# Attention scores as packed fp32 matmuls of 32-row groups, in place of stacked bf16 parts

**Profile.** One profiled execution on the slowest core, in us unless ns is written; L12 is line 12 of the kernel. 1 busy time (PEld: TensorE's weight loads), 2 busy tenths in 40 slices (PEclk: granted clock), 3 DMA queues, 4 the chain that ended last, 5 costly groups with the idle time before them and its releaser, 6 DMA issues.

```text
span 105.1 us, 2133 instructions; the slowest of 8 cores (100.7 to 105.1 us)
## 1 busy us (share of the span) xinstructions
PE 78.4 (75%) x766; PEld 57.6 (55%) x766; DVE 57.8 (55%) x217; ACT 46.2 (44%) x98; POOL 32.7 (31%) x86
## 2 busy tenths in 40 slices
PE   3979376990000469708999999999999999789980
PEld 3968164860000322107439776767687888488740
DVE  0420496860000499922566679899780509795921
ACT  6940058680000001004404877957988683416240
POOL 6610208479100002033602254563734024402000
PEclk9999999998555555555555699999999999999998
DMA  1999500999999999950000000000000100000111
GB/s 47 175 238 265 214 12 16 147 101 106 111 119 109 113 101 111 119 60 0 0 4 0 6 2 3 9 4 0 1 7 0 51 6 0 6 0 0 50 50 50
DMA packets 5224, 6.35 MB, mean 60 GB/s; under 512 B 734, under 2 KB 4446, under 8 KB 5214
## 3 DMA queue, kind: packets, MB, share of 16 engines
q1 hardware_dynamic: 5214, 6.22, 40.0%
HBM read 2.50 MB, written 0.52 MB: 29 GB/s over the span
## 4 chain that ended last, share of the span: by engine, by line
PE 53%; DMA 27%; DVE 8%; ACT 4%; SPq 2%; issue 2%; POOL 1%
DMA stack<-parts 13%; PE exp_bank L430 11%; PE pv_bank L448 10%; DMA x_sb<-x 8%; PE max_bank L397 8%; DMA stack<-max_rows 5%; PE turn_bank L329 4%; DVE masked_scores L664 3%; PE max_bank L400 2%; PE front_bank L513 2%; PE front_bank L497 2%; PE back_bank L505 2%; PE front_bank L480 2%; ACT parts L541 2%; PE back_bank L329 1%
## 5 line engine op out<-in xcount | busy, mean ns | idle before, releaser
L664 DVE CUSTOM_DVE_ANT_0 masked_scores<-max_bank,causal 128x128 bf16<-128x128 f32 (+3 forms) x64 | 28.4, 488 | 21.2 <-PE max_bank L400 19.6
L557 ACT ACTIVATE probs<-exp_bank 128x512 f32<-128x512 f32 x40 | 22.5, 595 | 14.0 <-PE exp_bank L430 13.7
L430 PE MATMUL exp_bank<-stack 99*128 99x128 bf16 x160 | 16.1, 238 | 3.4 <-DMA stack<-max_rows 3.4
L397 PE MATMUL max_bank<-stack 96*128 96x256 bf16 (+1 forms) x48 | 16.3, 390 | 1.3 <-DVE neg_max L664 1.0
L430 PEld LDWEIGHTS exp_bank<-stack 99*128 99x128 bf16 x160 | 12.3, 108 | 7.3 <-DMA stack<-max_rows 3.8
L400 PE MATMUL max_bank<-stack 96*128 96x128 bf16 x32 | 6.8, 300 | 12.4 <-DMA stack<-parts 11.6
L786 POOL TENSOR_SCALAR_AFFINE_SELECT probs<-probs 128x512 f32<-128x512 f32 x16 | 10.2, 645 | 16.0 <-ACT probs L557 15.9
L448 PE MATMUL pv_bank<-probs,values 128*32 128x128 f32 x288 | 11.9, 293 | 0.0
L400 PEld LDWEIGHTS max_bank<-stack 96*128 96x128 bf16 x32 | 3.5, 132 | 13.4 <-DMA stack<-parts 12.0
L551 ACT ACTIVATE max_rows<-turn_bank 12x128 bf16<-12x128 bf16 (+2 forms) x8 | 2.1, 259 | 18.1 <-PE turn_bank L329 18.1
L774 POOL CAST max_parts<-neg_max 128x4 bf16<-128x4 f32 (+2 forms) x8 | 1.5, 190 | 25.7 <-DVE neg_max L664 25.7
(11 more groups left out here) (119 smaller groups left out, 124.2 us busy)
## 6 DMA issues: line engine op xcount, KB each, us to landing
stack<-parts SPq DMA_DIRECT2D x12, 256.0 KB, 14.6
wmix_sb<-w_mix SPq DMA_DIRECT2D x1, 768.0 KB, 9.9
x_sb<-x SPq DMA_DIRECT2D x2, 256.0 KB, 5.8
wqk_sb<-w_qk SPq DMA_DIRECT2D x1, 512.0 KB, 5.9
out<-out_sb SPq DMA_DIRECT2D x4, 128.0 KB, 1.7
wproj_sb<-w_proj SPq DMA_DIRECT2D x1, 256.0 KB, 8.9
wv_sb<-w_v SPq DMA_DIRECT2D x1, 256.0 KB, 9.0
bproj_sb<-b_proj SPq DMA_DIRECT2D x1, 128.0 KB, 8.8
```

The costliest lines, as they stand in the source:

```text
L397: mm = pe.matmul(ps[:, e * w:e * w + halves * HS].rearrange("p (f k) -> p f k", f=halves), tokens_of(0, h, KROWS, t), keys_of_halves(h, KR ...
L430: mm = pe.matmul(exp_bank[n % 2][:, tile(b)], tokens_of(1, h, MROWS, kt), tokens_of(0, h, MROWS, t), start=True, stop=True)
L557: act.activation(probs[:, t % 2, c * S:(c + 1) * S], exp_bank[(EXP_BASE[t] + c) % 2][:], ACT.Exp, scale=SCALE)\
L664: dve.tensor_tensor_reduce(masked_scores[:, done % 4, 0:w], max_bank[n % 2][:, e * w:(e + 1) * w], causal[:, S - w:S], -1.0, -NEVER, ALU.a ...
```

**Old kernel.**

| what | value |
|---|---|
| time before, median of 3 | 111.69 us (105.28 to 112.13) |
| span of the profiled execution, slowest core | 105.1 us (cores 100.7 to 105.1) |
| time of the fastest run, beside it | 105.28 us |
| PE busy | 78.4 us (75%), 766 instructions |
| DVE busy | 57.8 us (55%), 217 instructions |
| ACT busy | 46.2 us (44%), 98 instructions |
| POOL busy | 32.7 us (31%), 86 instructions |
| chain that ended last | PE 53%, DMA 27%, DVE 8%, ACT 4% |

**Computes.**

```python
qkv = layernorm(x) @ c_attn_w + c_attn_b
q, k, v = split(qkv); each to [B, 16, 512, 16]
scores = einsum('bhqd,bhkd->bhqk', q, k) / sqrt(16)
attn = softmax(where(causal, scores, finfo.min))
# heads 0, 1, 2: probabilities of one third of the keys times 1.6, rows normalised again
x = x + (einsum('bhqk,bhkd->bhqd', attn, v) as [B, S, 256]) @ c_proj_w + c_proj_b
y = layernorm(x); y_prev = y shifted by one token
r = sigmoid((mu_r*y + (1-mu_r)*y_prev) @ W_r.T)
k = (mu_k*y + (1-mu_k)*y_prev) @ W_k.T
x = x + r * (square(relu(k)) @ W_v.T)
```

**Change tried.** The parts, the stack and all its DMAs go. Queries and keys stay fp32 in `qk`, each with its 16 dimensions in a row group of 32 partitions: the weights are laid out so that a 128-row tile of the projection holds eight heads, two in each row group of 32. Each bank of the projection is read twice (`e` = 0, 1), each time with the rows of the other head multiplied by zero, by VectorE (8 times) and ScalarE (8 times). In the zeroed rows of the keys, one row gets the bias 1; the queries are zero there. A score is then a fp32 matmul over 32 rows, and the matmuls of two to four PSUM fills, whose heads lie in different row groups, are issued in turns (a "burst", written with `|` in the order). The negated maxima are written into the column of `neg_max` that the row of ones has, transposed in fp32, and one addition on VectorE puts them into the queries. Maximum and exp fills share five banks in a ring. The orders of all engines, the other banks' use and the order of the input DMAs change with this. The diff is cut to its core (bodies that are only removed are left out, as are the old orders; the kernel above has them):

```diff
 PE_STEPS = """
+    warm0.0-9 hT0 warm1.0-2 hT1 qk0.2 qk0.3 qk0.0 qk0.1 v0 max1.4|max1.1|max0.3 qk1.3 qk1.0 qk1.1 max1.6|max0.1 max1.0|max0.2 qk1.2
+    max1.2|max1.3|max0.0 v1 turn0.0 max2.4|max2.7 max2.1|max2.8 turn1.0 bv0 max2.0|max1.7|exp1.2 max2.14|exp0.1
+    max2.10|max1.5|exp0.0 max3.11|exp0.2 turn1.1 max3.0|exp0.3 max3.6|max2.9|exp1.0 max2.5|max3.3 pv0.0
+    max2.13|max2.2|max2.3 pv0.1 max3.2|exp1.1 turn2.0 max2.6|max3.1|exp1.3 max2.11|max2.12 turn2.1 pv0.2
+    max3.4|max2.15|exp1.5 exp1.6|exp1.4 pv0.3 turn2.3 max3.9|exp2.0|exp1.7 exp2.1|exp2.3 turn2.2 pv1.0 heads0.0
+    pv1.1 max3.7|max3.5|exp2.2|exp2.8 pv1.2 attnT0 pv1.3 max3.15|exp2.6|exp2.4 turn3.0 proj0 turn3.1
+    max3.12|exp2.10|exp2.9|exp2.7 heads1.0 max3.10|exp3.0|exp2.5 pv2.0 max3.8|max3.13|exp2.11|exp3.2 pv2.1
+    exp3.1|exp3.3 max3.14|exp3.7|exp3.5 attnT1 pv2.2 turn3.2 pv2.3 exp3.10|exp3.9|exp3.8 exp3.4|exp3.6 turn3.3 proj1
+    heads2.0 exp3.14|exp3.11|exp3.12 exp3.15|exp3.13 pv3.0 attnT2 pv3.1 yT0 proj2 yT1 pv3.2 pv3.3 heads3.0 heads3.1
+    k1 yT2 attnT3 k0 proj3 r0 w0 r1 k2 yT3 r2 w1 k3 r3 w2 w3"""
...
-SP_STEPS = """
-    stack0.0-1 stack0.3-4 stack0.2 stack0.5 stack1.0-1 stack1.3-4 stack1.2 stack1.5 rows0.0 rows1.0 rows2.0-1
-    rows3.0-3 store0 store1 store2 store3"""
...
 def steps(text):
     for word in text.split():
-        kind_tile, _, indices = word.partition(".")
-        first, _, last = indices.partition("-")
-        for c in range(int(first or 0), int(last or first or 0) + 1):
-            yield kind_tile[:-1], int(kind_tile[-1]), c
+        yield [step for one in word.split("|") for step in pieces_of(one)]
+def pieces_of(word):
+    kind_tile, _, indices = word.partition(".")
+    first, _, last = indices.partition("-")
+    for c in range(int(first or 0), int(last or first or 0) + 1):
+        yield kind_tile[:-1], int(kind_tile[-1]), c
...
-    SLOTS = [(0, 0), (0, 1), (0, 2), (1, 0), (1, 1), (2, 0)]
-    KROWS = HD * len(SLOTS)
-    MROWS = KROWS + PARTS
...
+    MAX_HEADS = [4, 2, 1, 1]
+    MAX_FILLS = [H // m for m in MAX_HEADS]
+    EXP_FILLS = [H * (t + 1) // NT for t in range(NT)]
+    TURNS = [1, 2, 4, 4]
-    TURNS = [1, 1, 2, 4]
+    RING = 5
...
-        qk32 = sb("qk32", [P, HALVES, NQK, HS])
-        parts = sb("parts", [P, HALVES, 2 * PARTS, NF, HS], BF16)
-        stack = sb("stack", [MROWS, HALVES, HPF, 2, NF, HS], BF16)
+        qk = sb("qk", [P, SIDES, NF, 2, S])
+        qk_by_group = qk[:].rearrange("p s i e n -> p s (i e) n")
...
-        neg_max = sb("neg_max", [P, NT, H])
-        max_rest = sb("max_rest", [P, NT, H])
-        max_parts = sb("max_parts", [P, NT, PARTS * H], BF16)
-        max_rows = sb("max_rows", [PARTS * H, len(turns), P], BF16)
+        neg_max = sb("neg_max", [P, NT, NG, P])
...
-        max_bank = [bank(f"max_bank{i}") for i in range(2)]
...
+        ring = [bank(f"ring{n}") for n in range(RING)]
+        pv_bank, turn_bank, wide_bank = bank("pv_bank"), bank("turn_bank"), bank("wide_bank")
+        hT_bank = [ring[0], ring[1]]
+        qk_bank = [wide_bank, turn_bank, pv_bank, ring[RING - 1]]
+        v_bank = [ring[3], wide_bank]
+        last_wide, last_side, last_pv = ring[0], ring[1], ring[2]
...
+        def row_group(j):
+            return slice(j * VW, (j + 1) * VW)
+        def max_groups(t, c):
+            n = MAX_HEADS[t]
+            return range(c // GH * n, c // GH * n + n)
+        def exp_blocks(t, c):
+            return [divmod(c // GH * NT + b, t + 1) for b in range(NT)]
+        def turn_groups(t, r):
+            n = NG // TURNS[t]
+            return range(r * n, r * n + n)
...
+        def ring_of(step):
+            return ring[fills.index(step) % RING]
...
-            sp.dma_start(x_sb[:, 0:TPH], x[half(0)].rearrange("(n p) d -> p n d", p=P)).then_inc(x_loaded[0], 16)
+            for f in range(HALVES):
+                sp.dma_start(x_sb[:, f * TPH:(f + 1) * TPH], x[half(f)].rearrange("(n p) d -> p n d", p=P))\
+                    .then_inc(x_loaded[f], 16)
             sp.dma_start(wqk_sb[:], w_qk).then_inc(wqk_loaded, 16)
             sp.dma_start(columns_sb[:], columns).then_inc(columns_loaded, 16)
-            sp.dma_start(x_sb[:, TPH:NT], x[half(1)].rearrange("(n p) d -> p n d", p=P)).then_inc(x_loaded[1], 16)
+            sp.dma_start(wv_sb[:], w_v).then_inc(wv_loaded, 16)
             sp.dma_start(wproj_sb[:], w_proj).then_inc(wproj_loaded, 16)
             sp.dma_start(bproj_sb[:], b_proj[None, :].broadcast_to([P, D])).then_inc(bproj_loaded, 16)
-            sp.dma_start(wv_sb[:], w_v).then_inc(wv_loaded, 16)
             sp.dma_start(wmix_sb[:], w_mix).then_inc(wmix_loaded, 16)
-                if step == "stack":
...
-                if step == "rows":
...
-                if step == "store":
...
+            for t in range(NT):
+                sp.wait_ge(out_ready, on_dve["out", t, 0])
+                sp.dma_start(out[tile(t)], out_sb[:, t]).then_inc(stored, 16)
...
+            def ring_free(step):
+                n = fills.index(step)
+                if n >= RING:
+                    kind, t, c = fills[n - RING]
+                    if kind == "max":
+                        pe.wait_ge(max_ready, heads_through(t, c))
+                    else:
+                        pe.wait_ge(exp_done, on_act["exp", t, c])
+                elif n < 2:
+                    pe.wait_ge(hT_ready, NF * on_act["hT", n, 0])
+                elif ring[n] is v_bank[0]:
+                    pe.wait_ge(v_read, on_act["v", 0, 0])
+                elif ring[n] is qk_bank[3]:
+                    qk_bank_read(pe, HALVES - 1, 3)
...
+            def scores(t, c, n):
+                j, w, ps = c % GH, (t + 1) * P, ring_of(("max", t, c))
+                if n == 0:
+                    for g in max_groups(t, c):
+                        qk_ready(pe, t // TPH, 0, g)
+                        for f in range(t // TPH + 1):
+                            qk_ready(pe, f, 1, g)
+                    ring_free(("max", t, c))
+                g = max_groups(t, c)[n]
+                return pe.matmul(ps[:, n * w:(n + 1) * w], qk_by_group[row_group(j), 0, g, tile(t)],
+                                 qk_by_group[row_group(j), 1, g, 0:w], start=True, stop=True)
+            def shifted_scores(t, c, n):
+                j, ps = c % GH, ring_of(("exp", t, c))
+                if n == 0:
+                    for r in range(TURNS[t]):
+                        if any(g in turn_groups(t, r) for g, kt in exp_blocks(t, c)):
+                            pe.wait_ge(shifted, on_dve["add", t, r])
+                    ring_free(("exp", t, c))
+                g, kt = exp_blocks(t, c)[n]
+                return pe.matmul(ps[:, tile(n)], qk_by_group[row_group(j), 1, g, tile(kt)],
+                                 qk_by_group[row_group(j), 0, g, tile(t)], start=True, stop=True)
             pe.wait_ge(ident_ready, 1)
-            for step, t, c in pe_steps:
+            for burst in pe_bursts:
+                for n in range(NT):
+                    for step, t, c in burst:
+                        if step == "max" and n < MAX_HEADS[t]:
+                            mm = scores(t, c, n)
+                            if n == MAX_HEADS[t] - 1:
+                                mm.then_inc(max_ps, 1)
+                        if step == "exp":
+                            mm = shifted_scores(t, c, n)
+                            if n == NT - 1:
+                                mm.then_inc(exp_ps, 1)
+                step, t, c = burst[0]
...
-                if step == "max":
...
                 if step == "turn":
-                if step == "exp":
...
+                    pe.wait_ge(neg_max_zeroed, 1)
+                    pe.wait_ge(max_ready, max(heads_through(t, n) for n in range(MAX_FILLS[t])
+                                              if any(g in turn_groups(t, c) for g in max_groups(t, n))))
+                    turn_bank_free((step, t, c))
+                    for n, g in enumerate(turn_groups(t, c)):
+                        mm = pe.transpose(turn_bank[:, tile(n)], neg_max[:, t, g, :], ident[:])
+                    mm.then_inc(turn_ps, 1)
...
-            act.wait_ge(one_ready, 1)
-            rows = stack[KROWS:MROWS, :, :, 1].rearrange("p f h i t -> p (f h) (i t)").bitcast(F32)
-            act.activation(rows, ones[KROWS:MROWS, 0:1].unsqueeze(2).broadcast_to([PARTS, HALVES * HPF, NF * HS // 2]), ACT.Copy)\
-                .then_inc(ones_ready, 1)
...
+                if step == "qk":
+                    side, i, e = c // (2 * NF), c // 2 % NF, c % 2
+                    act.wait_ge(qk_ps, on_pe["qk", t, c // 2])
+                    act.wait_ge(ones_ready, 1)
+                    act.activation(qk[:, side, i, e, half(t)], qk_bank[c // 2][:, 0:HS], ACT.Identity,
+                                   bias=bias_columns[:, side, i, e:e + 1], scale=own[:, e:e + 1]).then_inc(qk_by_act, 1)
...
-                if step == "hi":
...
-                if step == "mid":
...
```

(120 more changed lines are left out.)

308 lines of the change are left out of this document (106 added, 202 removed).

**Effect.** The edit saved 8.3% of the run time.

The kernel after takes 101.36 us in the median of four runs (96.07, 97.06, 105.66, 105.87), the kernel before 111.91 us (105.28, 111.69, 112.13, 112.33). Between the lowest times, 96.07 and 97.06 us against 105.28 us, the ratio is 0.917, with a 95% interval of 0.897 to 0.938; it is not the ratio of the medians, which is 0.906. The profiled execution took 97.06 us, its slowest core 95.3 us. Forecast were 92 us, with a range of 86 to 99.

The account below looks back on a forecast made before the run. The DMAs building the stack and putting in the maxima, then VectorE's maxima, were taken to bound the kernel. Last maximum near 65 us plus a 27 us tail gave 92 us, against 105.28 us; range 86 to 99.

Parts of the forecast that it names:

- the first maximum: Start of VectorE's maxima, after the projections: near 19 us instead of 35, 16 us won by removing DMA steps and splitting.
- the last maximum: End of VectorE's stage: 41 us plus some 5 us for additions and evacuation, so near 65 us, 11 us earlier.
- VectorE pace this stage: From first to last maximum: VectorE's maxima set the pace once scores flow, 28.4 us in 64 reductions.
- the scores on TensorE: 32 bursts of 512-column fp32 fills at 0.88 us: 28 us, against 19 us for 84 old fills; about 3 us behind last maximum.
- the tail: Behind the last maximum, mostly TensorE's: 29 + 3 - 5 = 27 us, the 5 for feed-forward matmuls without waits between.
- The two ways to the other side: Scores: row groups do not overlap, near 130 us; VectorE-paced stage: clock falls to half, about 100 us. No separate chances.

Follow-up runs that it names:

- the run in pieces: Kernel after with the maxima's scores also cut into matmuls of 128 columns, issued in turns: 96.69 and 97.21 us at full clock, 106.1 and 106.9 us otherwise.
- the run with short maxima: Kernel after with each maximum taken over 128 columns only: 93.34 us in the one run at full clock, median of four 104.87 us.

**Why the prediction was right in direction and missed the size.**

The main cause of the outcome is the DMA wait that went. In the kernel before nothing could be done on the scores until twelve DMAs had built the stack; on the slowest cores the first maximum started at 35.7 us, and now starts at 19.3 us, without a DMA between the projections and the stores. With those DMAs taken out of the kernel before and nothing else of the change made, the cores of its better-clocked die fell from between 100 and 104 us to between 87 and 91 us. The kernel after stands at 92 to 95 us on cores at full clock, so about 5 us of that gain are given back: its stage from first to last maximum is 46.5 us long where that kernel's is 40 to 41, and what follows 29.5 where that kernel's is 26.6, while its first maximum is some 4 us earlier. How much of this is the dearer fp32 scores and how much the new order of work was not separated.

Point by point:

- What took the time out of the range is a term that the forecast does not have. It added up one core at full clock, 92 us, and took that for the time. In the two runs in which every core was at full clock the device took 96.07 and 97.06 us, inside the range. In the other two a pair of cores was granted 0.84 of the clock and took 104 us, which lifts the median to 101.36. The times of the kernel before lay apart already (105.28 us once, near 112 three times), and the forecast started from the 105.28. Another 1.8 us is the device time above the slowest span (97.06 and 95.3), where the kernel before had 0.2. So of the 9.4 us between 92 and 101.36, 4.3 are the pairs of cores, 1.8 the time around the span, 2.5 the part behind the last maximum, and 0.8 the part ahead of it.
- The forecast put the first maximum at 19 us, 16 us earlier. It came at 19.3, 16.4 us earlier on the slowest cores, and 13 to 18 us earlier core by core.
- It put the last maximum near 65 us; it ended at 65.8 us. The figure is near, the reason is wrong, and so the agreement is luck. The forecast had VectorE pace this stage. In the trace TensorE is busy 46.84 of its 47 us and VectorE 35.66. Maxima over 128 columns took 11.4 us of work from VectorE, and only some 3 us came off the span; second scores issued fill by fill took TensorE 7.4 us longer, and 6.5 us came on top of it. So TensorE's time passes nearly in full and VectorE's for a quarter. The stage of the old kernel ended at 78.5 us and not at 76, since the matmul that the chain shows at 75.46 us was the last but one of the maxima's; the stage was 42.9 us long, and grew by 3.6 us and not by 5.
- It priced the scores on TensorE at 28 us, a full-rate fp32 fill (0.88 us) for each of 32 bursts. They take 34.4 us in 19 stretches (a stretch is what TensorE does on scores between two other pieces of work). Within the late bursts the price is right: the trace shows three or two instructions starting together every 0.11 us. What was left out is the beginning and end of each stretch, and the waits: a stretch of a single burst takes 1.10 us (54.81 to 55.91 us), not 0.88, and of the 6.4 us too few, 1.8 went when VectorE's reductions were shortened. The rest, 4.6 us over 19 stretches, is 0.24 us for each on the mean (the first stretch, a burst of maxima alone, even takes 1.62 us); that it is the cost of changing between 32-row and full-height matmuls is a guess that no run isolated. Nor did the old kernel spend the 19 us that the forecast set against the 28: a fill was priced at 0.23 us, which is the full clock, and its clock was at half from 26 to 60 us.
- Of the kernel's own work, the step that failed most is the tail. The forecast took 29 us, added 3 us for dearer scores, and took off 5 us for feed-forward matmuls that would run without waits between: 27 us. There was nothing like 5 us to take off: the old tail was 26.5 us with TensorE busy in 22.60 of the 24.50 us up to its last matmul, and the new one is 29.5 us, with 26.26 of 26.30. Nor were the 3 us what was priced. TensorE is busy on second scores 4.14 us there, where it was 3.35; the products with the values went from 4.12 to 5.75 us and the first feed-forward matmuls from 3.10 to 4.30, because the new order leaves more of them behind the last maximum. So the tail grew mostly by work moved into it.
- The two ways to the other side did not come in this kernel. The row groups overlap: five fills of second scores took 1.99 us issued in turns and 3.64 us issued one by one, and the cores at full clock 99.6 to 101.5 us instead of 92 to 95. The price of 130 us that was named for this way is also not the sum of its terms, as 74 us of scores in place of 28, on 92 us, make 138. The clock stayed at full on the profiled core to the last matmul, with TensorE hardly idle. It was no safe margin: with the same matmuls issued fill by fill, four of eight cores in one run were at half for 7 to 14 us.

The gain of the clock deserves its own word, as the kernel before shows 0.50 through 28 to 45 us. Dummy matmuls that kept TensorE busy through the wait raised the mean clock of the better-clocked die from 0.85 to 0.91, and its spans did not move (100 to 104 us both). The clock fell to half again behind the wait, in 36 to 56 us, where TensorE was busy 15.31 of 20 us, and the stage was as long as before, 42 to 43 us. Without the DMA waits it fell to half too, for 17 us. What a full clock through the whole stage would be worth to the old kernel no run shows.

**What to carry to other kernels.**

A layout built by DMA in the middle of a kernel costs its latency nearly in full if nothing else can run: here it was 14.00 us in the chain, and the first maximum came some 11 us earlier on the mean when only these DMAs were gone. fp32 matmuls over 32 rows, packed two to four side by side, bought it out; scores and new order together gave back some 5 us of the 13. As an estimate from this kernel, price packed matmuls by the longest member of each burst, plus about a quarter of a microsecond for every stretch, and issue them in short pieces that alternate between row groups. Before crediting a tail with time given back, read TensorE's busy share in that tail, and list which work the new order moves into it. A busy share of 100% does not say that nothing holds an engine up: it was the same with 2.7 us of the stage cut away. Where two of four runs have cores at a lower clock, the median is not the sum of one core's work.

**What the runs showed of the hardware.**

- fp32 matmuls in different row groups start together to within 0.02 us, and three at once run each at the rate of one alone (one start, or three, every 0.11 us). The Trainium skill, "TensorE: Matmul & The Clock Gate", Part 3 (Packing small matmuls — row/col tiling), says that matmuls at different row positions run concurrently, with about 4 ns for each more of them, and gives 3.07 times for four tiles of 32 rows and 512 columns. In the trace the starts lie 6 to 7 ns apart in threes and 13 ns in twos, which is of that order.
- Long fp32 instructions in such groups pack worse. Ten of 512 columns, in bursts of three and two fills, took 3.16 us, where forty of 128, with the same columns, took 1.99 us. At 0.86 us a fill, five one after another would take 4.3 us (an estimate from the projections' rate), so the long ones gained 1.4 times. That is less than the 3.07 that the Trainium skill gives for four at once, and here the measurement decides. A quarter of the weight loads did not help them; what rule they follow is open.
- Loads hardly counted. The 96 more matmuls of the run in pieces, with their loads, cost about 0.5 us in all, though one of these loads is recorded at 185 ns. The same page of the Trainium skill, Part 2 (LDWEIGHTS, loading the stationary operand), says that a load's time follows its columns and not its rows; by it a load over 32 rows is no cheaper than over 128. No run here shows a load by itself.
- A granted clock between the two levels (1.2 and 2.4 GHz) came on single pairs of cores. In the run with short maxima four cores, 0, 1, 6 and 7, were at 0.81 from about 15 us to the last matmul and took 103 us, while the other four, two on each die, were at full and took 90 to 92.
- A core can be granted half the clock while its records show TensorE busy throughout. With the second scores issued fill by fill, core 4 was at 0.50 from 73.8 to 87.5 us, busy 13.70 of 13.70 us; with one matmul of 512 columns for each fill, core 3 was at 0.50 from 35.7 to 63.0 us, busy 27.30 of 27.30. The kernel after, as busy, stayed at full in its profiled run.
